# Three expert groups per attention step, fewer groups in the emptying steps, and 18 behind them

**Profiler page.** One profiled execution on the slowest core, in us unless ns is written; L12 is line 12 of the kernel. 1 busy time (PEld: TensorE's weight loads), 2 busy tenths in 40 slices (PEclk: granted clock), 3 DMA queues, 4 the chain that ended last, 5 costly groups with the idle time before them and its releaser, 6 DMA issues.

```text
span 898.8 us, 23238 instructions
## 1 busy us (share of the span) xinstructions
PE 702.3 (78%) x6142; PEld 472.1 (53%) x6142; DVE 660.2 (73%) x1976; ACT 576.2 (64%) x1313; POOL 545.7 (61%) x895
## 2 busy tenths in 40 slices
PE   3268998998899999899998798888988987566500
PEld 1035555665556666566665566565655655455400
DVE  5378989999998888888788877877877853434333
ACT  1227887887788887778886676677876775333400
POOL 8122346766566665556677666656766766667765
PEclk9569999999999999999999998999999999878855
DMA  2544555645556777666777666666765634779942
GB/s 72 165 105 119 127 145 140 167 132 159 145 151 173 183 184 185 167 172 175 186 204 205 164 165 161 174 165 164 188 162 152 188 116 129 209 218 277 296 120 76
DMA packets 189568, 147.98 MB, mean 165 GB/s; under 512 B 20612, under 2 KB 173924, under 8 KB 189444
## 3 DMA queue, kind: packets, MB, share of 16 engines
q1 hardware_dynamic: 119876, 98.18, 42.3%
q10 hardware_dynamic: 61376, 31.53, 12.3%
q0 software_dynamic: 8192, 16.79, 6.6%
HBM read 84.91 MB, written 60.95 MB: 162 GB/s over the span
## 4 chain that ended last, share of the span: by engine, by line
PE 40%; DVE 17%; DMA 11%; issue 10%; ACT 7%; SPq 6%; POOL 5%; ACTq 3%; POOLq 0%; DVEq 0%
PE mx_ps L1674 8%; PE st_ps L1709 8%; DVE negmax L1301 5%; PE o_ps L1723 5%; PE st_ps L1815 5%; PE misc L1655 3%; DMA k_aug<-k_d 3%; DMA mod_o<-mod_d 3%; POOL yg L817 2%; ACT pr L1000 2%; PE misc L1732 2%; PE misc L1663 2%; PE st_ps L1801 2%; DMA yg<-ys_d,gidx 2%; ACT xsT L1036 2%
## 5 line engine op out<-in xcount | busy, mean ns | idle before, releaser
L1301 DVE TENSOR_REDUCE negmax<-mx_ps 128x2 f32<-128x512 f32 x512 | 339.7, 685 | 55.9 <-PE mx_ps L1674 54.0
L1000 ACT ACTIVATE pr<-st_ps 128x512 f32<-128x512 f32 x512 | 289.8, 596 | 74.0 <-PE st_ps L1709 69.1
L1674 PE MATMUL mx_ps<-k_aug,q_aug 126*128 126x256 bf16 x1024 | 201.7, 282 | 56.6 <-DVE negmax L1301 36.2
L1709 PE MATMUL st_ps<-q_aug,k_aug 128*128 128x256 bf16 x1024 | 181.1, 279 | 13.4 <-ACT xsT L1036 8.9
L802 POOL DMA_INDIRECT xs_d<-h,slot x128 | 128.9, 1007 | 66.0 <-DVE slot L1404 40.2
L1674 PEld LDWEIGHTS mx_ps<-k_aug,q_aug 126*128 126x128 bf16 x1024 | 80.2, 99 | 149.7 <-issue 142.7
L817 POOL DMA_INDIRECT yg<-ys_d,gidx x128 | 124.9, 976 | 38.4 <-issue 32.7
L1723 PE MATMUL o_ps<-pr,v_aug 128*32 128x256 f32 x2048 | 137.0, 385 | 1.8 <-ACT oT L1006 1.3
L1709 PEld LDWEIGHTS st_ps<-q_aug,k_aug 128*128 128x128 bf16 x1024 | 99.2, 102 | 48.2 <-issue 32.7
L1723 PEld LDWEIGHTS o_ps<-pr,v_aug 128*32 128x32 f32 x2048 | 54.9, 109 | 50.4 <-issue 29.4
L681 POOL TENSOR_TENSOR qn<-qkvg,rstd 128x256 f32<-128x256 f32 x64 | 39.2, 635 | 66.2 <-DVE rstd L1226 65.4
(11 more groups left out here) (156 smaller groups left out, 1219.7 us busy)
## 6 DMA issues: line engine op xcount, KB each, us to landing
ys_d<-ys_sb ACTq DMA_DIRECT2D x72, 256.0 KB
xs_sb<-xs_d SPq DMA_DIRECT2D x228, 64.0 KB
q_aug<-q_d SPq DMA_DIRECT2D x64, 192.0 KB
mod_o<-mod_d SPq DMA_DIRECT2D x32, 256.0 KB
bias_p<-bias_d SPq DMA_DIRECT2D x32, 200.0 KB, 4.4
q_d<-parts SPq DMA_DIRECT2D x32, 192.0 KB, 2.3
k_d<-parts SPq DMA_DIRECT2D x32, 192.0 KB, 2.4
k_aug<-k_d SPq DMA_DIRECT2D x64, 96.0 KB
```

What stands on the lines that cost most here:

```text
L1000: nc.scalar.activation(pr[:, h % PR], st_ps[score_bank(b, h)][:], ACT.Exp, scale=SCALE).then_inc(exp_d, 1)
L1301: v.tensor_reduce(negmax[:, :, h], mx_ps[h % 2][:], AX.X, ALU.max, negate=True).then_inc(mx_d, 1)
L1674: last = t_.matmul(mx_ps[h % 2][:, qc], q_aug[b.par][0:MROW, h, qc * P:(qc + 1) * P], k_aug[b.par][0:MROW, h, :], start=True, stop=True)
L1709: last = t_.matmul(st_ps[score_bank(b, h)][:, kc], k_aug[b.par][:, h, kc * P:(kc + 1) * P], q_aug[b.par][:, h, :], start=True, stop=True)
```

**Timings so far.**

| | before |
|---|---|
| median of the runs | 901.55 us |
| the profiled execution | 900.87 us, span 898.8 us |
| PE busy | 702.3 us (78%) |
| DVE busy | 660.2 us (73%) |
| ACT busy | 576.2 us (64%) |
| POOL busy | 545.7 us (61%) |
| chain that ended last, by engine | PE 40%, DVE 17%, DMA 11%, issue 10%, ACT 7%, SPq 6%, POOL 5%, ACTq 3% |
| indirect DMAs of POOL | 128 scatters, mean 1007 ns; 128 gathers, mean 976 ns |

**Reference program.**

```python
h = layernorm(x) * (1 + ca) + sa                 # x: 32 batches x 256 tokens x 128, f32
x = x + ga * attention(h)                        # 16 heads of 8, q and k RMS-normed, sigmoid gate per head
h = layernorm(x) * (1 + cb) + sb

def ffn(h):                                      # 32 experts, 8192 tokens, top 2
    rw = softmax(h @ router_w.T)
    vals, idx = top_k(rw, 2)
    w = zeros_like(rw).at[arange(T)[:, None], idx].set(vals)
    return sum(h * w[:, e, None] @ expert_weights[e] for e in range(32))
x = x + gb * ffn(h)
```

**Patch.** Attention steps may hold three groups and emptying steps two, and no group is placed in a step from 38 on. The first three chunks take steps 14 to 18, 20 to 24 and 26 to 30; the fourth has three groups in each of steps 33 and 34, two in each of steps 35 to 37, and its last three join the 15 of the last chunk behind the steps, 18 in all. So 48 groups stand in attention steps, 6 in emptying steps and 18 behind. A chunk's combining starts after its last step, so 18 batches rather than 16 have a place within the steps. In the emptying steps ten small operations move from GpSimd to VectorE (the same bodies, with waits on VectorE), the orders of the engines change, and the copy of the table stands first on VectorE. Behind the steps GpSimd issues two gathers and then waits for one more group to be multiplied. The stores of zeros for the second and third set of regions become four of eight experts each rather than eight of four.

```diff
-PS, PD = 2, 4
+PS, PD = 3, 2
@@ schedule
-        while local < k.groups:
+        while local < k.groups and at < DRAIN + 3:
             n = min(PS if at < DRAIN else PD, k.groups - local)
             groups[at] = (k, [(g + i, local + i) for i in range(n)])
             g, local, at = g + n, local + n, at + 1
-        k.end = free = at
+        assert k is INNER[-1] or local == k.groups
+        behind += [(k, g + i, local + i) for i in range(k.groups - local)]
+        g += k.groups - local
+        k.end = free = at if local == k.groups else STEPS
     LAST.base = g
+    behind += [(LAST, g + i, i) for i in range(LAST.groups)]
@@ SyncE, step
-                load_groups(s + 1)
+                load_groups(s + 1, 0, 1)
                 store_parts(b1)
+                load_groups(s + 1, 1, 2)
+                load_heads(b1, 0)
...
-                load_heads(b1, 0)
                 load_max_rows(b2)
+                load_groups(s + 1, 2, PS)
                 store_x1(b4)
@@ GpSimd, drain_step
-                x_plus_bias(b4)
-                scale_wo(b4)
-                keep_slot(b7)
-                keep_weights(b8)
-                chosen(b6)
-                keep_index(b6)
-                scale_ln2(b5)
-                shift_ln2(b5)
-                chosen_ranks(b6)
-                less_largest(b6)
                 gather_in(s, 0, 1)
                 for k in range(TOPK * TB):
                     scatter(b6, k)
@@ GpSimd, behind the steps
+            done = BEHIND[0][1] + 2
             for n in range(COMBINED, NB):
-                gather(n, range(TOPK * TB))
+                for k in range(0, TOPK * TB, 2):
+                    gather(n, (k, k + 1))
+                    if chunk_of(n) is INNER[-1]:
+                        done = max(done, LAST.base - 1)
+                    if done < LAST.base + LAST.groups - 1:
+                        done += 1
+                        gp.wait_ge(ye_ps, done)
@@ ScalarE, attention_step (TensorE likewise: three expert_rows and three expert_out a step)
-                group_back(s - 1, 1)
+                group_back(s - 1, 2)
...
+                group_in(s, 0)
                 exp_head(b3, 7)
...
+                group_back(s, 0)
                 gate_exp(b2)
...
+                group_stored(s, 0)
+                group_in(s, 1)
...
-                group_back(s, 0)
+                group_back(s, 1)
...
-                group_stored(s, 0)
-                group_in(s, 1)
+                group_stored(s, 1)
+                group_in(s, 2)
@@ VectorE, the ten operations, of which one
+            def scale_wo(b):
+
+                wait(dve, xo_ld[b.par], 32 * (b.nth + 1))
+                wait(dve, wo_ps, b.n - 1)
+                dve.wait_ge(wob_d, b.n)
+                v.tensor_tensor(wo_b[:, b.par], wo[:], mod_o[:, b.par, 0, :], ALU.mult).then_inc(wob_d, 1)
@@ VectorE, drain_step
-                router_sum(b8)
-                top_logits(b6)
-                router_inverse(b8)
-                top_experts(b6)
-                one_hot(b6)
+                if s == DRAIN:
+                    keep_slot(b7)
+                table_out(s)
                 for qc in range(TB):
                     denominator(b4, qc)
...
+                top_logits(b6)
+                scale_ln2(b5)
+                shift_ln2(b5)
...
                 if combined_in(s - 1) is not None:
                     combine(combined_in(s - 1))
-                table_out(s)
```

More of the change, by code:

```diff
@@ L99, in schedule @@
 def schedule():
-    groups, g, free = {}, 0, 0
+    groups, g, free, behind = {}, 0, 0, []
     for k in INNER:
         k.base, at, local = g, max(k.start, free), 0
-        while local < k.groups:
+        while local < k.groups and at < DRAIN + 3:
             n = min(PS if at < DRAIN else PD, k.groups - local)
@@ L114, in schedule @@
             n += 1
-    return groups, combined
-GROUPS_IN, COMBINED_IN = schedule()
+    return groups, combined, behind
+GROUPS_IN, COMBINED_IN, BEHIND = schedule()
 COMBINED = len(COMBINED_IN)
@@ L147, in ring_order @@
         heads(s - 3, [3])
-        if len(groups_of(s - 1)) > 1:
-            order.append(("out", groups_of(s - 1)[1][0]))
-        heads(s - 3, range(4, 8))
+        order.extend(("out", group) for group, _ in groups_of(s - 1)[2:])
+        heads(s - 3, range(4, 7))
         order.extend(("in", x) for x in g[:1])
-        heads(s - 3, range(8, 13))
+        heads(s - 3, [7, 8])
         order.extend(("out", x) for x in g[:1])
+        heads(s - 3, [9, 10])
+        order.extend(("in", x) for x in g[1:2])
+        heads(s - 3, [11, 12])
+        order.extend(("out", x) for x in g[1:2])
         heads(s - 3, [13, 14])
-        order.extend(("in", x) for x in g[1:])
+        order.extend(("in", x) for x in g[2:])
         heads(s - 3, [15])
@@ L570, in load_group, with load_groups @@
                     sp.dma_start(xs_sb[:, g % XB, k, :], xs_d[chunk.set][bass.ds(rows[k], UR), :]).then_inc(xt_ld[g % XB], 16)
-            def load_groups(s):
-                for g, local in groups_of(s):
+            def load_groups(s, lo, hi):
+                for g, local in groups_of(s)[lo:hi]:
                     load_group(GROUPS_IN[s][0], g, local)
+                if DRAIN + 3 <= s < STEPS and lo == 0:
+                    for chunk, g, local in BEHIND[2 * (s - DRAIN - 3):2 * (s - DRAIN - 2)]:
+                        load_group(chunk, g, local)
             def final_loads(b):
@@ L598, in step @@
                     final_loads(combined_in(s))
-                if s == LAST.hi + 6:
-                    for local in range(XB):
-                        load_group(LAST, LAST.base + local, local)
-                load_heads(b1, 0)
                 load_max_rows(b2)
+                load_groups(s + 1, 2, PS)
                 store_x1(b4)
             run(step)
[L608 to L613, removed]
+            stored = sum(at < STEPS - 2 for at in COMBINED_IN)
+            loaded = COMBINED
+            for i in range(XB, len(BEHIND)):
+                load_group(*BEHIND[i])
+                if i % 2 == 1 and loaded < stored + FB:
+                    final_loads(loaded)
+                    loaded += 1
+                elif i % 2 == 1:
                     final_store(stored)
-                    final_loads(stored + FB)
-                    stored += 1
+                    final_loads(loaded)
+                    stored, loaded = stored + 1, loaded + 1
             for n in range(stored, NB):
+                while loaded < min(n + FB, NB):
+                    final_loads(loaded)
+                    loaded += 1
                 final_store(n)
-                if n + FB < NB:
-                    final_loads(n + FB)
             for i in range(FB):
@@ L971, in gate_exp @@
                     zero_leads(0, LEADS + 3 * b.n, 3)
-                elif b.n < 8 * SETS:
-                    zero_leads(b.n // 8, 4 * (b.n % 8), 4)
+                elif b.n < 8 + 4 * (SETS - 1):
+                    zero_leads(b.n // 4 - 1, LEADS * (b.n % 4), LEADS)
             @of_batch
@@ L1051, in load_behind @@
             def load_behind(g):
[L1053 to L1056, removed]
+                places = [(GROUPS_IN[q][0], *group) for q in sorted(GROUPS_IN) for group in groups_of(q)] + BEHIND
+                if shared(g + XB) and g + XB < len(places):
+                    load_half(*places[g + XB])
             def rows_back(g):
@@ L1071, in group_in @@
                     rows_in(groups_of(s)[i][0])
-                    load_behind(groups_of(s)[i][0])
+                    if s < DRAIN:
+                        load_behind(groups_of(s)[i][0])
             def group_back(s, i):
@@ L1128, in drain_step @@
                 if s == DRAIN:
-                    group_back(s - 1, 1)
-                    group_stored(s - 1, 1)
+                    group_back(s - 1, 2)
+                    group_stored(s - 1, 2)
                 ln2_normalise(b5)
-                router_exp(b7)
                 group_in(s, 0)
@@ L1135, in drain_step @@
                 group_in(s, 1)
+                h2_transposed(b5)
+                router_exp(b7)
                 group_back(s, 0)
-                h2_transposed(b5)
-                group_in(s, 2)
-                group_stored(s, 0)
                 norms_log(ahead, b0, b4)
@@ L1142, in drain_step @@
                 group_back(s, 1)
-                group_in(s, 3)
+                group_stored(s, 0)
                 group_stored(s, 1)
[L1145 to L1151, removed]
+                for g, _ in groups_of(s):
+                    load_behind(g)
             def step(s, *batches):
@@ L1160, in _ @@
             run(step)
[L1163 to L1167, removed]
+            rows_in(BEHIND[0][1])
+            load_behind(BEHIND[0][1])
+            for i, (chunk, g, local) in enumerate(BEHIND):
+                if i + 1 < len(BEHIND):
                     rows_in(g + 1)
@@ L1170, in _ @@
                 rows_back(g)
```

(123 more changed lines are left out.)

7 lines of the change are left out of this document (3 added, 4 removed).

**Outcome.** The kernel now needs 4.2% more time.

| | before | after |
|---|---|---|
| median of the runs | 901.56 us | 939.54 us (935.66 to 944.0, 10 runs) |
| ratio to before | | 1.0416, 95% interval 1.0387 to 1.0445 |
| span of the profiled execution | 898.8 us | 940.8 us |
| end of the last exp (attention) | 747.7 us | 802.4 us |
| copy of the last table | 801.7 us | 842.2 us |

The kernel is 4% slower. First the page of after: its busy line and its chain by engine. The chain has less PE, but more of SyncE's queue (SPq, 6% before).

The account below looks back on a forecast made before the run. Attention steps were taken to set the pace up to 742 us, then the last chunk's chain of table, expert rows and gathers. 901.5 + 12 (attention) - 25 (table) - 10 (behind) = 878.5 us, range 862 to 895.

Parts of the forecast that it names:

- part behind attention: From the last exp to the end: table 25 us sooner and 10 us back behind it; 35 in the slower case's sum.
- six groups at 1.7 us: Attention steps: six more groups at about 1.7 us, plus three more batches of gathers and combining, end attention 12 us later.
- three stretches: Attention steps of before with two groups: 21.7, 24.7 and 22.2 us a step, against 19.1 without groups.
- slower three-group steps as the way to lose: Attention: PE, ScalarE and SyncE's queue wait on each other, 17 steps cost 4 us more each; about 918 us; slower 0.06.
- the empty steps: Four attention steps between chunks without groups: 16 us given back in the slower case's sum.
- Table sooner: Emptying steps: the last chunk's table comes 35 us after attention instead of 60, 25 us gained.
- Groups behind the steps: Behind the steps: three added groups pass mostly while scatters land; 10 us back, last gathers still follow the last store.
- The forecast's reason: Behind the steps: the loads no longer start late behind four groups' work, the ground for 10 us back.

**Why the prediction was wrong.**

**Direction and size.** The forecast was 878 us, faster; measured were 939.5 us, 4% slower. Main cause: the attention steps, not what follows them. The last exp, where attention ends, ended at 802.4 us instead of 747.7, 54.8 us later, where the forecast had 12. The part behind attention did get shorter, 151.1 to 138.4 us in the profiled executions, but by 12.7 us and not by 35.

**The step that failed: six groups at 1.7 us.** The forecast counted the net number of groups that move into attention steps (42 to 48) and priced each by the mean cost of a group in a two-group step. Its own three stretches give 1.3, 2.8 and 1.55 us a group; 1.9, the upper end of what it used, is their mean. But neither the count nor the price holds. Steps 14 to 33 (each from one copy of the maxima's rows to the next) grew from 460.9 to 507.0 us, and this splits as follows.

- 18.0 us come with no third group at all. With the change's orders but two groups a step, these steps took 478.9 us. The forecast took the new places of groups on TensorE and ScalarE to be free. Three steps without combining (15 to 17) took 22.45 us each instead of 21.24, for the same 566 matrix instructions, and 0.84 of the 1.2 us are TensorE idle (not busy with matrix instructions). It isn't SyncE's order: with the loads in the order of before these steps took 22.47 us. Nor is it mainly ScalarE's wait for the turned attention output: halving that wait left 22.39 us. Nor the larger stores of zeros: four steps behind the last of them still took 22.57 us against 21.51. The new places are left, by exclusion.
- 28.1 us come from three groups instead of two, although four steps then hold none. A step without groups took 18.65 us, with two 22.45 us, with three 25.31 us. In the steps where batches are combined too, three-group steps took 26.6 to 28.4 us, most with a granted TensorE clock of 0.94 of full speed (2.4 GHz).

The split is rough: the other two kernels with two groups and nearly the same orders took 477.7 and 485.2 us for steps 14 to 33, with other granted clocks. TensorE's idle time splits more evenly, from 49.0 us before to 64.5 and 65.5 with two groups, SyncE's order put back or not, and to 79.5 with three.

Counted by steps and not by net groups, the growth comes out: 13 of these steps grew by 4.07 us (21.24 to 25.31), three by 1.21 with two groups in the new places, and four gave back 2.59 by holding none, 46 us in all. This is an estimate from steps 15 to 17 and one empty step; that it meets the measured 46.1 us so closely is partly luck, since later steps combine too and have other clocks.

**What a third group hits.** Its loads stood in SyncE's queue ahead of the second half of the next head loads (queries and keys of eight heads, q_aug and k_aug), and moved these from 2.6 to 5.8 us behind the load of the rows of the maxima. That load itself waits in the queue, and what stands behind it is issued later: from 300 to 440 us SyncE stood 16.7 us in six waits for the maxima's rows. The Trainium skill says in "DMA: Bandwidth & Descriptors", section "Anatomy of one DMA — SWDGE (gpsimd) path", that any semaphore wait happens on the issuing sequencer before dispatch. The trace agrees: it shows these six waits in SyncE's own queue, ahead of the issue.

TensorE then waits for the transfer of k_aug, 1.3 us a time and 6.5 us in all from 300 to 440 us, where it waited 0.2 us before. The transfer's 4.83 us in the chain of waits are not what it costs. That place of the loads alone, put into the kernel before, gave 933.1 us in all, and steps of 23.72 and 23.93 us at a granted clock of 1.00 (24.57 us in the mean of three, one of them at 0.93). But with that place mended, the kernel after still took 936.7 us and 24.15 us a step, since TensorE's extra work and the other waits between engines make a limit of almost the same height. With both the loads moved and three quarters of TensorE's work for the third group taken out, the step fell to 23.54 us and the time to 924.2 us; thinning the work alone gave 0.22 us a step. So no single one of these is the cause of the third group's price. TensorE had 1.3 us idle in a step before; a third group brought 1.78 us of work, and the idle time did not shrink but grew to 3.62 us.

**The reading of the trace that should have warned.** TensorE was busy 59.7 of 63.7 us in three steps of before, so a third group's 1.78 us could not be hidden whole in the 1.3 us idle of such a step, even without a new wait. The forecast did name slower three-group steps as the way to lose, at 4 us over a two-group step; 25.31 against 21.24 us is 4.1 us. It priced that at 918 us because it gave the part behind attention 35 us, and the empty steps 16 us, where 2.59 us in each of four make about 10; and it counted 17 steps, where 14 have three groups and three have two.

**Table sooner: right in kind, half the size.** The copy of the last table came 39.8 us after the last exp instead of 54.0, a gain of 14.2 us where 25 was forecast. The forecast counted 60 us before, from 742 us on, but the last exp ended only at 747.7. The 14.2 us that the copy had stood behind the table's last operation, with a combine in between, became 4.9 us.

**Groups behind the steps: wrong.** The forecast let the three added groups pass while the scatters land, with 10 us back. From the table to the end of the last store took 56.4 us, against 53.9. The kernel has TensorE wait for the copy of the last table ahead of all 18 groups, the three of the fourth chunk too, which don't need it; so none of them is turned sooner. TensorE's timeline of after shows the table being turned, then the first rows behind the steps, which wait for its copy:

```profile
841.18 1.01 PE L1881 MATMUL misc<-ident,ucol 128*1 128x128 f32 x4
842.79 1.94 PE L1894 MATMUL st_ps<-ident,xs_sb 128*128 128x128 f32 x8 [0.59 <-DVE table L1453]
```

Then a group costs a round of ScalarE: copy in, two loads for a later group, copy back, store. The chain of after shows one round, 2.80 us from one copy in (xsT) to the next:

```profile
851.58 0.53 ACT xsT L1045
...
852.26 0.34 ACTq L1057
...
852.76 0.38 ACTq L1057
...
853.24 0.61 ACT ys_sb L1069
853.87 0.41 ACTq L1073
...
854.38 0.53 ACT xsT L1045
```

Three more groups are three more rounds, an estimated 8 us. The forecast's reason came true in part: the loads no longer start as late, and the first copy in stood 4.8 us behind the table's copy instead of 8.4. The gathers of the last chunk followed the last store as before, 37.9 us against 37.7, as forecast.

**What stays open.** Ahead of step 14, where no group runs, after took 5.5 us longer for steps 3 to 13 (210.1 against 204.7 us); among the kernels made from after this was 204.8 to 210.6 us, so it isn't a cost of the groups. In two of these steps the granted clock was 0.92 and 0.93 where it had been 1.00, and they hold 3.9 of the 5.5 us. Which places of the groups on TensorE and ScalarE make the 1.2 us a step was not tried one by one. The waits of 300 to 440 us say where the time went: with two groups a step in the new places TensorE stood idle 6.6 us ahead of turning and multiplying a group's rows (1.4 before) and 2.6 us ahead of scores that waited for an exp (0.2), while 3.0 us of waiting for ScalarE's copy of turned rows were gone.

**What to carry to other kernels.**

When work is moved into a pipeline's steps, price it on the fullest stream of that step, with the idle time left there, and not by its mean cost in lighter steps: here the third group cost 2.9 us where the mean of the first two was 1.9. Count the steps that grow and the steps that shrink, each at its own price, and not the net number of groups. Look where the loads stand in an in-order issue queue: four loads ahead of a load that the next step waits for cost about 2.5 us a step by themselves, at the same granted clock. Read a transfer's price from the waits for it (1.3 us a time) and not from its length in the chain (4.83 us). When one suspected limit is taken away and the time hardly moves, look for a second of the same height before calling the first innocent: here each alone made steps of 23.8 to 24.2 us, and both together 25.3.

**What was not expected of the hardware.**

TensorE's matrix instructions of a two-group step, 566 in three steps in both orders, were busy 59.71 us in the old order and 60.82 us in the new one, at a granted clock of 1.00 (2.4 GHz) in both. In steps of after with combining the mean granted clock of a step was 0.94 in most and 0.88 in one: the three steps from 470.42 us, with TensorE idle 4.9 us each, had 0.94, where three steps of before from 441.44 us, idle 2.2 us each, had 0.98. But idle time in a step does not go with a lower clock everywhere: the step of after from 712.47 us, with TensorE idle 6.0 us, had 1.00. Over steps 14 to 33 the mean clock was nearly the same, 0.97 before and 0.96 after, so a lower clock is no main cause of the longer attention. What brought it down in single steps was not tested by itself.
